# Spreading a routing row with TensorE and re-ordering the side work of a two-layer expert MLP kernel

## The chip, the cores and the metric

The kernel runs on one core of one Trainium2 chip. The metric is the device time of that core in microseconds (us), median of the runs. Five engines work in parallel, each in its own program order and held back only by semaphores: TensorE (PE in the profile; its weight loads are PEld), VectorE (DVE), ScalarE (ACT), GpSimd (POOL) and SyncE (SP, which here only issues DMAs).

## The reference

Eight sequences `x[b]` of 256 positions and 128 features pass two residual blocks. Row `cond[b]` (8 numbers) picks the experts of both.

```python
# block 0: one expert of 8, hidden 256, chosen by argmax(cond[b])
up, gate = x @ W_up[e].T + b_up[e], x @ W_gate[e].T + b_gate[e]
x = x + (silu(up) * gate) @ W_down[e].T + b_down[e]
# block 1: top 2 of 8 experts, hidden 512, weights from a softmax over cond[b]; and one shared expert
mlp(x, g, u, d) = (gelu(x @ g) * (x @ u)) @ d
x = x + w[b,0] * mlp(x, expert 0) + w[b,1] * mlp(x, expert 1) + mlp(x, shared)
```

Everything is float32.

## The kernel before

**Arithmetic.** For accuracy each float32 operand of most matmuls is split into a rounded part (`_hi`, type fp32r) and a rest (`_lo`), and a product is three matmuls of 128x256: hi by hi, lo by hi, hi by lo (lines 742, 743, 746). ScalarE rounds the weights (a CAST, `round_*`), GpSimd subtracts to get the rest (`rest_*`). The first two sequences' block 0 is done in plain float32 matmuls, each of which the profile counts as two instructions (lines 765, 774, 786).

**Stages.** Block 1 of a sequence b is six steps s: two for the shared expert (k = 0), two for each chosen one (k = 1, 2). A step has an up/gate part `up1` (12 matmuls) and a down part `down1` (6). TensorE runs `up1` two steps ahead of `down1`, and beside step 1 and step 5 of sequence b it does block 0 of sequence b + 2 (`up0`, 12 matmuls, and `down0`, 6). The other engines follow the same loop over steps, each with its own list of side work (`W0_AT`, `W1_AT`, `X_AT` and the like say at which step). No planner orders it: the order in which each engine's function is written is the order in which it runs.

**Start.** SyncE loads `route_sb` (cond, 8 rows), then `cond_sb` (cond spread by the DMA over 128 partitions), then the first piece of the shared weights. VectorE takes the argmax of `route_sb` (`top_i`); SyncE reads it and issues the expert loads: `load0_first` (the first sequence's block 0 weights, line 282), then the others. TensorE first runs 12 matmuls on constants (`keep_warm`, line 887), waits for line 282's load, and does `up0_first(0)`, `gate0_first_rows(0)`, `down0_first(0)`, the same for sequence 1, and enters block 1. From `cond_sb` VectorE computes the two mixing weights of each sequence (lines 575 to 603), with one Exp on ScalarE in between (line 541).

**Pieces named by the prediction.** The shared weights come in three pieces, those of the first expert 1 as `W1_FIRST` 0 and 1 of 512 columns and a down piece. `rest_shared(1)` is at first VectorE's (line 583). `sigmoid(1)` on GpSimd (line 378) follows ScalarE's `half_tanh(1)` (line 468), and VectorE's `silu(1)` (line 616) follows it. TensorE's third `up1` (expert 1, first half) needs `rest_w1_first(0)` of GpSimd (line 357), its fifth (expert 2) needs `rest_w1(2, 0)` (line 351), and `up0(3)` needs the first piece of `rest_w0(3, ...)` (line 339). `down1` of a step needs `rest_h` of VectorE (line 679), which needs ScalarE's `round_h` (line 488).

Of the kernel before, what the change touches and what calls it, by code (L numbers as in the profile page):

```python
# [21 lines left out]
E, TOP_K = 8, 2  # L22
# [41 lines left out]
W1_AT = {0: (2, 1, 0), 3: (1, 0, 1), 4: (2, 0, 1), 5: (1, 1, 1)}  # L64
X_AT = 2
X_PIECES = ((0, AHEAD), (AHEAD, AHEAD + 2), (AHEAD + 2, B))
WARM = 12
WEIGHTS_PAD, MOVING_PAD = 120, 48


def program(nc, x_t, cond, w0_packed, w1_packed, shared_packed, out_t):
    ctx = ExitStack()
    with ctx:
        def sb(name, shape, dt=F32):
            return ctx.enter_context(nc.sbuf_tensor(name, shape, dt))
# [4 lines left out]
        def sem(name):  # L80
            return ctx.enter_context(nc.semaphore(name))


        cond_sb = sb("cond_sb", [P, B, E])
        top_v = sb("top_v", [P, B, E])
        route_sb = sb("route_sb", [B, E])
        route_v = sb("route_v", [B, E])
# [51 lines left out]
        out1_ps = ps("out1_ps")  # L139
        up0_ps, gate0_ps = ps("up0_ps"), ps("gate0_ps")  # L140
        out0_ps = up0_ps

        def loaded(b, odd):

# [85 lines left out]
        y_done = sem("y_done")  # L230
        stored = sem("stored")
        cond_loaded = sem("cond_loaded")
        route_loaded = sem("route_loaded")
        route_v_done = sem("route_v_done")

# [4 lines left out]
        def x_piece(n):  # L240

            lo, hi = X_PIECES[n]
            return x_t[lo * S * P:hi * S * P].rearrange("(p s) -> p s", p=P)
# [10 lines left out]
        @block.sync  # L254
        def _(sp):
            sp.dma_start(route_sb[:, :], cond.rearrange("(b e) -> b e", e=E)).then_inc(route_loaded, 16)
            sp.dma_start(cond_sb[:, :, :].rearrange("p b e -> p (b e)"),
                         cond.partition_broadcast(P)).then_inc(cond_loaded, 16)

            def load_shared(n):  # L260
                lo, hi = SHARED_PIECES[n]
# [70 lines left out]
        def _(pool):  # L332
# [53 lines left out]
            def layer1(b, odd, first=False, with0=True, last=False, residual=True):  # L386

                pieces = b * len(W1_AT) + len(W1_AT) - 1
                for s in range(STEPS):
                    if first and s == 1:  # L390
                        rest_w1(*W1_AT[0][:2], pieces, 0)
                    elif s in W1_AT and not (first and s == 0):
                        k, n, ahead = W1_AT[s]
                        if not ahead or not last:
                            rest_w1(k, n, pieces + sorted(W1_AT).index(s), (odd + ahead) % 2)
                    if s in W0_AT and with0 and not (first and s == 0):
                        rest_w0(b + AHEAD, W0_AT[s])
                    if s == BIAS_AT and with0 and not first:
                        halve_bias(b + AHEAD)
                    if s == X_LO_AT and residual:  # L400
                        rest_x1(b + 1)
                    if s == SIGMOID_AT and with0 and not first:
                        sigmoid(b + AHEAD)
                    if s == X_AT and b + AHEAD + 1 < B:
                        rest_x(b + AHEAD + 1)

            rest_shared(0)
            halve_bias(1)
            pool.wait_ge(shared_split[1], 1)
            sigmoid(1)  # L410
            rest_w1_first(0)
            rest_shared(2)
# [9 lines left out]

        @block.scalar
        def _(act):
            act.dma_start(x[:, 0:AHEAD * S], x_piece(0)).then_inc(x_loaded[0], 16)

            def round_x(b):
# [108 lines left out]
                nc.scalar.copy(w1_hi[0][:, lo:hi], w1_raw[0][0][:, lo:hi]).then_inc(shared_hi_done[n], 1)  # L536


            round_shared(0)
            act.wait_ge(top_d_done, 1)  # L540
            nc.scalar.activation(top_e[:, :, :], top_d[:, :, :], ACT.Exp).then_inc(top_e_done, 1)
            act.wait_ge(zeroed, 1)
            nc.scalar.activation(table_out[:, 0:1], table_in[:, :], ACT.Silu)
            silu(0)
            nc.scalar.activation(table_out[:, 1:2], table_in[:, :], ACT.Gelu_apprx_tanh)
            round_shared(1)
            half_tanh(1)
            round_w1_first(0)
            round_shared(2)
            gelu(0, 0)  # L550
            round_w1_first(1)
# [6 lines left out]
        def _(dve):  # L558
# [7 lines left out]
            def step(ins):  # L566

                ins.then_inc(route_step, 1)
                steps[0] += 1
                dve.wait_ge(route_step, steps[0])  # L570


            dve.wait_ge(cond_loaded, 16)
            for b in range(B - 1):
                nc.vector.max(top_v[:, b, :], cond_sb[:, b, :])
            step(nc.vector.max(top_v[:, B - 1, :], cond_sb[:, B - 1, :]))
            nc.vector.tensor_tensor(top_d[:, :, :], top_v[:, :, :], top_v[:, :, 0:1].to_broadcast([P, B, E]),
                                    ALU.subtract).then_inc(top_d_done, 1)

            def rest_shared(n):  # L580
                lo, hi = SHARED_PIECES[n]
                dve.wait_ge(shared_hi_done[n], 1)
                nc.vector.tensor_tensor(w1_lo[0][:, lo:hi], w1_raw[0][0][:, lo:hi], w1_hi[0][:, lo:hi].bitcast(F32),
                                        ALU.subtract).then_inc(shared_split[n], 1)

            def softmax_sum():
                dve.wait_ge(top_e_done, 1)
# [98 lines left out]
            def layer1(b, odd, first=False, residual=True, with0=True, last=False):  # L686

                for s in range(STEPS):
                    if last and s == STEPS - 2:
                        rest_h(b * STEPS + s, s)  # L690
                        product(b * STEPS + s + 1, b, s + 1, HALF)
                    elif last and s == STEPS - 1:
                        rest_h(b * STEPS + s, s, HALF)
                    elif first and s in (0, SILU_AT):
                        rest_h(b * STEPS + s, s)
                        product(b * STEPS + s + 1, b, s + 1)
                    else:
                        if s < STEPS - 1:
                            product(b * STEPS + s + 1, b, s + 1)
                        else:  # L700
                            product((b + 1) * STEPS, b + 1, 0)
                        rest_h(b * STEPS + s, s)
                    if first and s == 0:
                        rest_x(AHEAD)
                    if s == 0 and not first:
                        residual1(b - 1)
                    if residual:
                        if s == (X_HI_AT if first else RESIDUAL_AT):
                            residual0(b + 1)
                    if first and s == TANH_AT:  # L710
                        sigmoid(AHEAD)
                        silu(AHEAD)
                    if with0:
                        if s == SILU_AT and not first:
                            silu(b + AHEAD)
                        if s == PRODUCT_AT:
                            product0(b + AHEAD)
                        if s == REST_AT:
                            rest_h0(b + AHEAD)
# [5 lines left out]
            residual0(0)  # L725
            round_x1(0)
            rest_x1(0)
            rest_shared(1)
            silu(1)
            product(0, 0, 0)  # L730
            product0(1)
# [7 lines left out]
        def _(pe):  # L739
# [142 lines left out]
            def keep_warm(n):  # L882
# [3 lines left out]
                for _ in range(n):  # L886
                    nc.tensor.matmul(out1_ps[:, :], ones_w, ones_m, start=True, stop=True)

            keep_warm(WARM)
            pe.wait_ge(x_loaded[0], 16)  # L890
            up0_first(0)
# [54 lines left out]
```

## Time and profile before

| | us |
|---|---|
| median of 3 runs | 128.1 (127.71 to 128.27) |
| the profiled execution's own time | 128.25 |
| its span, first to last instruction | 126.4 |

Busy share of the span: PE 96%, PEld 92%, ACT 80%, DVE 71%, POOL 69%. The DMA engines are busy for the first third and thin out after it. A duration of a PE row is longer than the distance to the next row's start, as matmuls overlap in the pipeline: the distance from start to start is what a matmul costs.

### The profile page before, as it was taken

The page shows a single profiled execution, that of the slowest core. Times are in us where ns is not written, and L with a number is a line of the kernel's source. Part 1 is how long each engine was busy: PE and PEld are TensorE (multiplying, and loading weights), DVE is VectorE, ACT ScalarE, POOL GpSimd, SP SyncE. Part 2 cuts the span into 40 slices and gives each one's busy share as a digit, 9 for nine tenths or more (in the row PEclk, how much of TensorE's full clock was granted, in tenths as well). Part 3 has the DMA queues.
Part 4 walks back from the last instruction along what each step waited for, and adds up shares of the span by engine and source line. Part 5 has one row for each costly group of instructions (what it writes and reads, how often), then busy time and mean ns, then how long its engine had stood idle before and what let it go on. Part 6 is the DMA issues. An engine that isn't in the chain of part 4 may idle for free.

```text
span 126.4 us, 2834 instructions
## 1 busy us (share of the span) xinstructions
PE 121.7 (96%) x1008; PEld 116.7 (92%) x1008; DVE 90.2 (71%) x176; ACT 100.5 (80%) x187; POOL 87.1 (69%) x76
## 2 busy tenths in 40 slices
PE   7969999999999999999999999999999999999991
PEld 2259999999999999999999999999999999999991
DVE  1375895997729974798739974698639975758591
ACT  4388999998679977998779977998769966985660
POOL 0121999999977995699587995699566971597000
PEclk9999999999999999999999999999999999999999
DMA  3789998495495029700783029300780010001001
GB/s 89 209 253 342 424 418 352 134 309 198 132 339 196 0 71 341 258 0 0 265 278 127 0 48 350 150 0 5 243 296 0 5 44 3 0 0 42 5 0 42
DMA packets 5934, 18.85 MB, mean 149 GB/s; under 512 B 800, under 2 KB 1952, under 8 KB 5920
## 3 DMA queue, kind: packets, MB, share of 16 engines
q1 hardware_dynamic: 5776, 18.41, 41.5%
q10 hardware_dynamic: 144, 0.26, 0.8%
q8 instruction: 8, 0.13, 0.5%
q14 instruction: 6, 0.05, 0.1%
HBM read 17.62 MB, written 1.05 MB: 148 GB/s over the span
## 4 chain that ended last, share of the span: by engine, by line
PE 91%; DMA 4%; DVE 1%; ACT 1%; SPq 1%; issue 1%; ACTq 0%
PE up_ps L742 11%; PE up_ps L746 11%; PE up_ps L743 11%; PE gate_ps L746 10%; PE gate_ps L742 10%; PE gate_ps L743 10%; PE out_ps L746 9%; PE out_ps L742 9%; PE out_ps L743 9%; DMA w_raw<-w 3%; PE up_ps L765 1%; DMA route_sb<-cond 1%; PE out_ps L786 1%; PE up_ps L786 1%; PE gate_ps L774 1%; ACT silu L460 1%
## 5 line engine op out<-in xcount | busy, mean ns | idle before, releaser
L351 POOL TENSOR_TENSOR w_lo<-w_raw,w_hi 128x512 fp32r<-128x512 f32 (+1 forms) x31 | 56.5, 1844 | 10.4 <-ACT w_hi L452 10.2
L663 DVE SCALAR_TENSOR_TENSOR up_ps<-gelu_h,mix,up_ps 128x512 f32<-128x512 f32 x31 | 23.4, 754 | 23.4 <-PE up_ps L746 22.4
L481 ACT ACTIVATE gelu_h<-gate_ps 128x512 f32<-128x512 f32 (+1 forms) x49 | 28.9, 592 | 10.3 <-PE gate_ps L746 10.1
L742 PE MATMUL up_ps<-x_hi,w_hi 128*128 128x256 f32 x107 | 29.6, 277 | 0.0
L743 PE MATMUL gate_ps<-x_hi,w_lo 128*128 128x256 f32 x107 | 29.5, 276 | 0.0
L746 PE MATMUL gate_ps<-x_lo,w_hi 128*128 128x256 f32 x107 | 29.5, 276 | 0.0
L742 PE MATMUL gate_ps<-x_hi,w_hi 128*128 128x256 f32 x107 | 29.5, 276 | 0.0
L743 PE MATMUL up_ps<-x_hi,w_lo 128*128 128x256 f32 x107 | 29.5, 276 | 0.0
L746 PE MATMUL up_ps<-x_lo,w_hi 128*128 128x256 f32 x107 | 29.5, 276 | 0.0
L679 DVE TENSOR_TENSOR h_lo<-up_ps,h_hi 128x512 fp32r<-128x512 f32 x42 | 28.7, 684 | 0.1
L452 ACT CAST w_hi<-w_raw 128x512 fp32r<-128x512 f32 (+1 forms) x31 | 26.0, 841 | 2.1 <-PE out_ps L746 2.1
L488 ACT CAST h_hi<-up_ps 128x512 fp32r<-128x512 f32 x42 | 24.5, 583 | 0.5 <-DVE up_ps L663 0.4
L746 PE MATMUL out_ps<-h_lo,w_hi 128*128 128x256 f32 x86 | 23.9, 278 | 0.0
L743 PE MATMUL out_ps<-h_hi,w_lo 128*128 128x256 f32 x86 | 23.7, 276 | 0.0
L742 PE MATMUL out_ps<-h_hi,w_hi 128*128 128x256 f32 x86 | 23.7, 276 | 0.0
L742 PEld LDWEIGHTS up_ps<-x_hi,w_hi 128*128 128x128 f32 x107 | 20.1, 188 | 0.1
L743 PEld LDWEIGHTS up_ps<-x_hi,w_lo 128*128 128x128 f32 x107 | 20.1, 188 | 0.0
L746 PEld LDWEIGHTS up_ps<-x_lo,w_hi 128*128 128x128 f32 x107 | 20.1, 188 | 0.0
L746 PEld LDWEIGHTS gate_ps<-x_lo,w_hi 128*128 128x128 f32 x107 | 20.1, 188 | 0.0
L742 PEld LDWEIGHTS gate_ps<-x_hi,w_hi 128*128 128x128 f32 x107 | 20.1, 188 | 0.0
L743 PEld LDWEIGHTS gate_ps<-x_hi,w_lo 128*128 128x128 f32 x107 | 20.1, 188 | 0.0
L746 PEld LDWEIGHTS out_ps<-h_lo,w_hi 128*128 128x128 f32 x86 | 16.1, 188 | 0.1
(100 smaller groups left out, 196.0 us busy)
## 6 DMA issues: line engine op xcount, KB each, us to landing
w_raw<-w SPq DMA_DIRECT2D x15, 768.0 KB, 4.8
w_raw<-w SPq DMA_DIRECT2D x7, 386.5 KB, 5.6
out_t<-x SPq DMA_DIRECT2D x8, 128.0 KB, 4.3
w_raw<-shared SPq DMA_DIRECT2D x3, 256.0 KB, 5.0
w_raw<-w SPq DMA_DIRECT2D x1, 512.0 KB, 6.4
x<-x_t SPq DMA_DIRECT2D x1, 512.0 KB, 7.9
w_raw<-w SPq DMA_DIRECT2D x1, 258.5 KB, 3.3
x<-x_t ACTq DMA_DIRECT2D x1, 256.0 KB, 2.8
```

The lines of the kernel that those rows point to most:

```text
L351: nc.gpsimd.tensor_tensor(w1_lo[k][:, lo:hi], w1_raw[k][odd][:, lo:hi], w1_hi[k][:, lo:hi].bitcast(F32), ALU.subtract).then_inc(w1_split[k ...
L452: nc.scalar.copy(w1_hi[k][:, lo:hi], w1_raw[k][odd][:, lo:hi]).then_inc(w1_hi_done, 1)
L460: nc.scalar.activation(chunk(silu0[b], c), up0_at(b, c), ACT.Silu, bias=bias0(b, c)).then_inc(silu0_first, 1)
L481: nc.scalar.activation(gelu_h[s % H_RING][:, cols], gate1_ps[s % GATE_RING][:, cols], ACT.Gelu_apprx_tanh).then_inc(gelu_done, 1)
L488: nc.scalar.copy(h_hi[slot(n)][:, cols], h_at(s, parts)[:, cols]).then_inc(h_hi_done, 1)
L663: ins = nc.vector.scalar_tensor_tensor(h_at(s, parts)[:, cols], gelu_h[r][:, cols], mix[:, bass.ds(b * TOP_K + k - 1, 1)], up, ALU.mult, A ...
L679: nc.vector.tensor_tensor(h_lo[r][:, cols], h_at(s, parts)[:, cols], h_hi[r][:, cols].bitcast(F32), ALU.subtract).then_inc(h_lo_done, 1)
L742: nc.tensor.matmul(out, w_hi, m_hi, start=start, stop=False)
L743: nc.tensor.matmul(out, w_lo, m_hi, start=False, stop=False)
L746: return nc.tensor.matmul(out, w_hi, m_lo, start=False, stop=stop)
L765: last = nc.tensor.matmul(up0_at(b, c), raw0(b)[:, cols], row(x, b), start=True, stop=True)
L786: last = nc.tensor.matmul(out0_at(b), raw0(b)[:, cols], chunk(h0_at(b), c), start=c == 0, stop=c == C0 - 1)
```

## The change

The spread of cond over the partitions: one row of 64 numbers is loaded on ScalarE's queue, and TensorE multiplies it by a column of ones into PSUM (`spread_cond`), with 4 of the constant matmuls ahead of it and 7 behind; VectorE's `max` reads it there. On ScalarE, Exp comes ahead of `round_shared(0)`, and `round_w1_first(0)` ahead of `half_tanh(1)`. `rest_shared(1)` goes from VectorE to GpSimd, ahead of `sigmoid(1)`. In the loop, GpSimd does `rest_w0` ahead of `rest_w1` in step 0. In the first sequence VectorE does `rest_x(2)` in step 1 behind `residual0(1)`, not in step 0, and `silu(2)` in step 3 behind the product, not in step 2.

```diff
-WARM = 12
+WARM_BEFORE, WARM = 4, 7
-        cond_sb = sb("cond_sb", [P, B, E])
+        cond_row = sb("cond_row", [1, B * E])
+        cond_ps = gate1_ps[1]
@@ sync
-            sp.dma_start(cond_sb[:, :, :].rearrange("p b e -> p (b e)"),
-                         cond.partition_broadcast(P)).then_inc(cond_loaded, 16)
@@ gpsimd, layer1
                     if first and s == 1:
                         rest_w1(*W1_AT[0][:2], pieces, 0)
-                    elif s in W1_AT and not (first and s == 0):
+                    if s in W0_AT and with0 and not (first and s == 0):
+                        rest_w0(b + AHEAD, W0_AT[s])
+                    if s in W1_AT and not (first and s < 2):
                         k, n, ahead = W1_AT[s]
                         if not ahead or not last:
                             rest_w1(k, n, pieces + sorted(W1_AT).index(s), (odd + ahead) % 2)
-                    if s in W0_AT and with0 and not (first and s == 0):
-                        rest_w0(b + AHEAD, W0_AT[s])
@@ gpsimd, start
             halve_bias(1)
-            pool.wait_ge(shared_split[1], 1)
+            rest_shared(1)
             sigmoid(1)
@@ scalar
+            act.dma_start(cond_row[:, :], cond.rearrange("(o n) -> o n", o=1)).then_inc(cond_loaded, 16)
             act.dma_start(x[:, 0:AHEAD * S], x_piece(0)).then_inc(x_loaded[0], 16)
...
-            round_shared(0)
             act.wait_ge(top_d_done, 1)
             nc.scalar.activation(top_e[:, :, :], top_d[:, :, :], ACT.Exp).then_inc(top_e_done, 1)
+            round_shared(0)
...
             round_shared(1)
+            round_w1_first(0)
             half_tanh(1)
-            round_w1_first(0)
@@ vector
-            dve.wait_ge(cond_loaded, 16)
+            dve.wait_ge(cond_spread, 1)
             for b in range(B - 1):
-                nc.vector.max(top_v[:, b, :], cond_sb[:, b, :])
+                nc.vector.max(top_v[:, b, :], cond_ps[:, b * E:(b + 1) * E])
...
-                    if first and s == 0:
-                        rest_x(AHEAD)
...
+                    if first and s == X_HI_AT:
+                        rest_x(AHEAD)
                     if first and s == TANH_AT:
                         sigmoid(AHEAD)
-                        silu(AHEAD)
                     if with0:
-                        if s == SILU_AT and not first:
+                        if s == SILU_AT:
                             silu(b + AHEAD)
...
-            rest_shared(1)
             silu(1)
@@ tensor
+            def spread_cond():
+                pe.wait_ge(cond_loaded, 16)
+                nc.tensor.matmul(cond_ps[:, 0:B * E], nc.const_aps.tensor(1.0, (1, P), F32), cond_row[:, :],
+                                 start=True, stop=True).then_inc(cond_spread, 1)
+
+            keep_warm(WARM_BEFORE)
+            spread_cond()
             keep_warm(WARM)
```

## Rows read from the trace of the kernel before

**Rows 1.** The page: span, and the chain that ended last by engine.
```profile
span 126.4 us, 2834 instructions
...
PE 91%; DMA 4%; DVE 1%; ACT 1%; SPq 1%; issue 1%; ACTq 0%
```

**Rows 2.** Windows: stretch, busy us of each engine (instructions), clock, DMA share, GB/s.
```profile
34.00:124.00 90.00, 89.74 (x788) 89.41 (x786) 66.41 (x118) 72.56 (x136) 63.81 (x53) 1.00 0.32 110
```

**Rows 3.** The chain in order of time, first 10 us: start, us, what.
```profile
0.73 1.35 DMA route_sb<-cond
...
3.49 3.34 DMA w_raw<-w
```

**Rows 4.** Timeline of PE: start us, us, instruction [idle before].
```profile
0.76 5.28 PE L887 MATMUL out_ps<-const-bfloat16-1.0 128*128 128x512 bf16 x12 [0.76 <-PEq L939]
6.96 0.67 PE L765 MATMUL up_ps<-x,w_raw 128*128 128x256 f32 x2 [0.92 <-DMA w_raw<-w]
...
14.65 0.28 PE L742 MATMUL gate_ps<-x_hi,w_hi 128*128 128x256 f32 x1
...
20.99 0.28 PE L742 MATMUL gate_ps<-x_hi,w_hi 128*128 128x256 f32 x1
...
26.47 0.28 PE L742 MATMUL out_ps<-h_hi,w_hi 128*128 128x256 f32 x1
...
33.84 0.28 PE L746 MATMUL out_ps<-h_lo,w_hi 128*128 128x256 f32 x1
34.05 0.39 PE L742 MATMUL up_ps<-x_hi,w_hi 128*128 128x256 f32 x1
```

**Rows 5.** Timeline of SyncE's queue, start.
```profile
1.20 0.37 SPq L257 DMA_DIRECT2D cond_sb<-cond  x1
1.62 0.42 SPq L262 DMA_DIRECT2D w_raw<-shared  x1
...
6.15 0.33 SPq L297 DMA_DIRECT2D w_raw<-w  x1
```

**Rows 6.** DMA issues: what, queue, count, KB each, us to landing.
```profile
x<-x_t ACTq DMA_DIRECT2D x1, 256.0 KB, 2.8
w_raw<-w SPq DMA_DIRECT2D x1, 256.0 KB, 5.1
...
cond_sb<-cond SPq DMA_DIRECT2D x1, 32.0 KB, 3.3
```

**Rows 7.** Timeline of ACT, start.
```profile
7.22 0.20 ACT L543 ACTIVATE table_out<-table_in 128x1 f32<-128x1 f32 x1
...
10.54 0.62 ACT L536 CAST w_hi<-w_raw 128x512 fp32r<-128x512 f32 x1 [0.45 <-DMA w_raw<-shared]
11.31 0.84 ACT L468 ACTIVATE tanh<-up_ps,half_bup 128x256 f32<-128x256 f32 x2
```

**Rows 8.** Timeline of POOL.
```profile
12.35 0.63 POOL L378 TENSOR_SCALAR sigmoid<-tanh 128x512 f32<-128x512 f32 x1 [2.45 <-DVE w_lo L583]
12.93 1.31 POOL L357 TENSOR_TENSOR w_lo<-w_raw,w_hi 128x512 fp32r<-128x512 f32 x1
...
18.30 2.42 POOL L351 TENSOR_TENSOR w_lo<-w_raw,w_hi 128x1024 fp32r<-128x1024 f32 x1
...
32.70 1.29 POOL L339 TENSOR_TENSOR w_lo<-w_raw,w_hi 128x512 fp32r<-128x512 f32 x1
```

**Rows 9.** Timeline of DVE.
```profile
4.51 0.58 DVE L575 MAX8 top_v<-cond_sb 128x8 f32<-128x8 f32 x7 [1.99 <-DMA cond_sb<-cond]
...
11.58 0.69 DVE L583 TENSOR_TENSOR w_lo<-w_raw,w_hi 128x512 fp32r<-128x512 f32 x1
...
22.29 0.88 DVE L616 SCALAR_TENSOR_TENSOR silu<-up_ps,w_raw,sigmoid 128x256 f32<-128x256 f32 x2
...
24.61 0.76 DVE L663 SCALAR_TENSOR_TENSOR up_ps<-gelu_h,mix,up_ps 128x512 f32<-128x512 f32 x1 [0.19 <-PE up_ps L746]
25.28 0.69 DVE L679 TENSOR_TENSOR h_lo<-up_ps,h_hi 128x512 fp32r<-128x512 f32 x1
```

More of the change, by code:

```diff
@@ L232, in program @@
         cond_loaded = sem("cond_loaded")
+        cond_spread = sem("cond_spread")
         route_loaded = sem("route_loaded")
@@ L570, in step @@
                 dve.wait_ge(route_step, steps[0])
-            dve.wait_ge(cond_loaded, 16)
+            dve.wait_ge(cond_spread, 1)
             for b in range(B - 1):
-                nc.vector.max(top_v[:, b, :], cond_sb[:, b, :])
-            step(nc.vector.max(top_v[:, B - 1, :], cond_sb[:, B - 1, :]))
+                nc.vector.max(top_v[:, b, :], cond_ps[:, b * E:(b + 1) * E])
+            step(nc.vector.max(top_v[:, B - 1, :], cond_ps[:, (B - 1) * E:B * E]))
             nc.vector.tensor_tensor(top_d[:, :, :], top_v[:, :, :], top_v[:, :, 0:1].to_broadcast([P, B, E]),
                                     ALU.subtract).then_inc(top_d_done, 1)
[L580 to L584, printed above, removed]
             def softmax_sum():
```

## The prediction

> **What bounds the kernel now.** I read the page first: the chain that ended last is 91% TensorE, and DMA is the only other share of note, 4% [rows 1]. Then the windows: from 34 to 124 us TensorE is busy 89.74 of 90.00 us, with 788 matmuls, so one costs 0.114 us, and no other engine is above 72.56 [rows 2]. The reader is to see that the loop is TensorE's own length. No edit takes a matmul out of it, so the change can win only in two places: ahead of the stream, and in the few spots where TensorE waits inside it.
>
> For the first I read the chain in order of time: `route_sb` lands 1.35 us after its issue, the argmax and SyncE's register work follow, and at 3.49 SyncE issues the first expert load, which takes 3.34 us and lands at 6.83 [rows 3]. TensorE's first real matmul starts at 6.96 after 0.92 us idle [rows 4]. From there TensorE is nearly gapless, so a load that lands d earlier moves the whole kernel by d, if nobody else is late. For the second I read TensorE's timeline: between the matmuls at 33.84 and 34.05 lie 0.21 us instead of 0.11 [rows 4]. The second is `up0(3)`, whose `w0_lo` GpSimd finishes at 32.70 + 1.29 = 33.99 [rows 8]. That is a stall of 0.10 us.
>
> **The spread of cond.** It removes one DMA issue from SyncE's queue: the shared weights are issued at 1.62 behind cond's issue at 1.20 [rows 5], so they go 0.42 us earlier. The expert load doesn't: it waits for `route_sb`, whose place is unchanged. What it can gain is an emptier queue: the 32 KB of cond in rows of 256 bytes take 3.3 us to land, more than the 256 KB of x, 2.8 us [rows 6]. Bounds for d: 0 if the load was never behind cond; 3.34 - 2.8 = 0.54 if it becomes as quick as x, which had its queue to itself. I take 0.3, the middle, as it shares the queue with the shared weights either way.
>
> Added on ScalarE's queue: one issue of cond's row ahead of that of x. x lands some 0.4 us later, at 0.72 + 0.4 + 2.8 = 3.9, three us before it is used, so it costs nothing. On TensorE: the row should land like `route_sb`, about 2.1. Four constant matmuls at 5.28 / 12 = 0.44 us end at 0.76 + 1.76 = 2.5 [rows 4], so the wait hardly holds. The 64-column matmul is an eighth of a 512-column one: 0.06 us by columns, 0.44 at most if it costs a whole one. Then seven more: 2.5 + 0.1 to 0.4 + 3.1 = 5.7 to 6.0, ahead of the load's landing in each case (6.83 - 0.54 = 6.3). Behind this wait on TensorE are only those seven.
>
> VectorE's eight `max` then start at about 3.0 in place of 4.51 [rows 9]. Reading PSUM instead of SBUF could double their 0.58 us and still be early. The mixing weights come some 1.5 us earlier, but nobody waits for them: their user is `product(2)` at about 17 us.
>
> **ScalarE's start.** Exp ahead of `round_shared(0)` lets the Silu table load, and the small activation behind it (7.22 to 7.42 [rows 7]), come earlier with the shared weights, about 0.4 us. That pays nothing by itself: `silu(0)` can't start before TensorE's `up0_first`. It is the cover for d, since with 7.42 kept an expert load more than about 0.3 us earlier would have found ScalarE busy.
>
> **The second shared piece to GpSimd and the order of ScalarE.** VectorE loses 0.69 us at 11.58 [rows 9]; GpSimd gains about 1.30, by its 512-column piece at 12.93 (1.31 [rows 8]). GpSimd was idle there for 2.45 us [rows 8]: from ScalarE's cast, 10.54 + 0.62 = 11.16 [rows 7], it runs to 12.46, beside where `sigmoid(1)` began before, 12.35. What decides is ScalarE: `round_w1_first(0)` now stands ahead of the tanh and waits for the load issued at 6.15 with 5.1 us to landing, 11.25 [rows 5, 6]. Cast 0.62, tanh 0.84, less 0.10 by which ScalarE's instructions overlap (my estimate): 12.61, and the sigmoid would be 0.28 late against 12.35. How much earlier does that load land? Bounds 0 and 0.42 (the whole of the issue freed). I take 0.18: an eighth of what 256 KB adds to the smallest load, (2.8 - 1.35) / 8 [rows 3, 6]. So GpSimd's row from here on is 0.28 - 0.18 = 0.10 late.
>
> Who waits for GpSimd: TensorE's third `up1` at 14.65, of which the piece is done at 12.93 + 1.31 = 14.24, slack 0.41; the fifth at 20.99, its piece done at 18.30 + 2.42 = 20.72, slack 0.27 [rows 4, 8]. Of each slack 0.05 goes to the semaphore and the start, an estimate from 33.99 to 34.05. With GpSimd 0.10 late, the fifth leaves 0.27 - 0.05 - 0.10 = 0.12: TensorE can be 0.12 early and no more. At the bound of 0 for the load it is -0.06 (a stall of 0.06); at 0.42 it is 0.36.
>
> **VectorE's side work in the first sequence.** `rest_x(2)` moves by one step; it is now due before `up0(2)` at about 19.6, and VectorE idles 1 us there: nothing. `silu(2)`, 0.88 us [rows 9], moves from ahead of `rest_h(3)` to between `product(4)` and `product(5)`, where VectorE idled only 0.19. The two instructions that it leaves come forward, but they wait for ScalarE's `round_h(3)`; bounds 0 and 0.79, and I take 0.1, since ScalarE has hardly a gap there. So `product(5)` starts 0.88 - 0.08 (overlap) - 0.19 - 0.1 = 0.5 late, at 25.1, and `rest_h(4)` ends near 25.28 + 0.69 + 0.45 = 26.4. TensorE wants it at 26.47 [rows 4]: slack 0.07, where it had been 0.50. This is the tightest place of the changed kernel: a TensorE that comes more than 0.07 early waits there, however early it started.
>
> **`rest_w0` ahead of `rest_w1` on GpSimd.** It is ready one piece of 1.29 us sooner, at 32.7 instead of 33.99, and the stall of 0.10 at 34.05 goes. The piece that it passes (line 351, down weights of expert 2) is late by 1.3 and is due only four steps later, over 7 us. Next late there: nothing that I see.
>
> **The sum.** d = 0.30 at the start, capped to 0.12 by GpSimd and to 0.07 by VectorE; plus 0.10 from the stall: 0.17 us. Profiled: 128.25 - 0.17 = 128.08. The median of the runs shown is 0.15 below the profiled execution, so 127.93, said as 127.9. A measurement of this kernel tells about 0.5%, 0.64 us, from no change; this is inside.
>
> **Rivals.** (a) The load of the start was really held by cond's small packets, all loads come 0.4 to 0.6 us earlier, and ScalarE and GpSimd move along, so the caps move too: gain 0.54 + 0.10 = 0.64, 127.5; with more than that it would be measurably faster. For it: 3.3 us for 32 KB. Against: ScalarE is full from 12 us on, and waits for a landing as late as 13.5.
> (b) The clock. The constants ran at 512 / 440 = 1.16 columns per ns, the 1.2 GHz level, all twelve of them, though the page prints a granted clock of 1.00; the loop runs 256 / 114 = 2.2, the 2.4 level [rows 2, 4]. So the rise came after twelve constants, and the trace doesn't say how much of them it needed. The change takes one away and puts a wait among the others. Each us of TensorE work at the lower level costs 0.5 us. If the rise misses the first 3 us of the plain matmuls (bounds 1 and 5), the cost is 1.5: 129.4, slower. It decides as soon as the rise comes later than 6.7. Against: the last constant still ends within 0.2 us of where it did.
> The Trainium skill, in "TensorE: Matmul & The Clock Gate", section "What's actually happening", has the array throttled to half by default and released by activity; by that rule fewer constants can only delay the rise. The twelve slow constants agree with it.
> (c) The thin slacks break: cond makes no difference to the loads (the bounds of 0), GpSimd is 0.28 late, `rest_h(4)` comes 0.2 to 0.4 late: stalls of 0.06 + 0.3, less 0.10: 128.1 + 0.3 = 128.4.
>
> **Chances.** Forecast 0.58, (a) 0.15, (b) 0.12, (c) 0.15. Faster by over 0.64 us needs (a) at its far end or more: 0.11. Slower needs (b), or (c) at three times its size: 0.16. No measurable change: 0.73. The range takes in (a) to 0.7 below and (c) to 0.7 above, and leaves out (b): 127.3 to 128.8.
>
> **What would show it.** Right: first plain matmul at 6.5 to 6.8; the tanh of sequence 1 behind the cast of w1's first piece; the third `up1` at 14.5 to 14.6; an idle TensorE of 0.1 to 0.3 us in all between 20 and 27 us; no gap at `up0(3)`. Wrong: a first matmul at 6.96 (d = 0); plain matmuls at twice their distance (b); the loop from 34 to 124 us with more or less than 0.114 us a matmul, which no step here accounts for.

## The result and the profile after

| | before | after |
|---|---|---|
| median of the 4 runs of each, us | 127.99 (127.71 to 128.27) | 130.12 (129.83 to 131.56) |
| profiled execution, its own time, us | 128.25 | 129.87 |
| its span, us | 126.4 | 128.0 |

The medians are 2.13 us apart; over all runs the ratio is 1.0189, 95% interval 1.0108 to 1.0269. The change makes the kernel some 1.9% slower, clear of noise. The prediction said 127.9 and no measurable change, range 127.3 to 128.8. It was wrong, in direction too. The two profiled executions differ by 1.62 us, and the reading below is of those.

The page of after, its span and the chain that ended last by engine [rows 1]:

```profile
span 128.0 us, 2836 instructions
...
PE 89%; DMA 3%; DVE 3%; issue 2%; ACT 1%; SPq 1%; ACTq 0%
```

TensorE has 2 points less of the chain, VectorE 2 more, and "issue", time for which the profile shows no releaser, 1 more. Neither VectorE nor "issue" was in the sum.

TensorE's timeline of after [rows 4]: the start, the first block of sequence 0 in block 1, and `up0(2)`.

```profile
2.56 0.69 PE L885 MATMUL gate_ps<-cond_row,const-float32-1.0 1*128 1x64 f32 x2
3.17 3.17 PE L880 MATMUL out_ps<-const-bfloat16-1.0 128*128 128x512 bf16 x7
6.69 0.67 PE L758 MATMUL up_ps<-x,w_raw 128*128 128x256 f32 x2 [0.35 <-DMA w_raw<-w]
...
11.99 0.28 PE L746 MATMUL up_ps<-x_hi,w_lo 128*128 128x256 f32 x1
12.39 0.39 PE L749 MATMUL gate_ps<-x_lo,w_hi 128*128 128x256 f32 x1
...
19.65 0.28 PE L739 MATMUL out_ps<-h_lo,w_hi 128*128 128x256 f32 x1
21.11 0.36 PE L735 MATMUL up_ps<-x_hi,w_hi 128*128 128x256 f32 x1 [1.18 <-issue]
```

The start came as forecast: the first plain matmul at 6.69, 0.28 us earlier than 6.96. It is lost at 12.39, 0.40 us from start to start instead of 0.11 (0.29 of wait, and the next matmul comes 0.11 late too), and far more is lost at 21.11, 1.46 us after the matmul before it. The profile puts the second gap down to "issue". The code tells what TensorE waits for: 12.39 is the first matmul that needs `x1_lo` of sequence 0 (line 749, after the wait for `x1_lo_done`), and 21.11 is `up0(2)`, which needs `x_lo` of sequence 2 (`x_first_lo`). VectorE makes both. Its timeline in after [rows 9]:

```profile
10.96 1.38 DVE L647 TENSOR_TENSOR x_lo<-x,x_hi 128x256 fp32r<-128x256 f32 x1
...
18.07 0.47 DVE L638 SCALAR_TENSOR_TENSOR x<-up_ps,w_raw,x 128x256 f32<-128x256 f32 x1
18.46 2.55 DVE L667 TENSOR_TENSOR x_lo<-x,x_hi 128x256 fp32r<-128x256 f32 x1
```

Both subtractions are of 128x256 numbers. Before, the one took 0.43 us and the other 0.54; now 1.38 and 2.55. They ran into GpSimd's work; its timeline in after [rows 8]:

```profile
10.75 1.31 POOL L345 TENSOR_TENSOR w_lo<-w_raw,w_hi 128x512 fp32r<-128x512 f32 x1 [1.04 <-ACT w_hi L537]
12.16 0.66 POOL L378 TENSOR_SCALAR sigmoid<-tanh 128x512 f32<-128x512 f32 x1
...
16.73 1.29 POOL L339 TENSOR_TENSOR w_lo<-w_raw,w_hi 128x512 fp32r<-128x512 f32 x1
18.35 3.80 POOL L351 TENSOR_TENSOR w_lo<-w_raw,w_hi 128x1024 fp32r<-128x1024 f32 x2 [0.33 <-ACT w_hi L453]
```

GpSimd's instruction at 10.75 ends at 12.06, VectorE's at 10.96 + 1.38 = 12.34: 0.28 later. The first of the two at 18.35 takes 2.38 and ends at 20.73 (the next starts at 20.69); VectorE's ends at 18.46 + 2.55 = 21.01: 0.28 later again. The neighbour at 18.07, which reads PSUM, takes its 0.47. Those two equal distances are the lead that the experiments follow.

Where the 1.62 us lie, from the starts of the same matmuls in both timelines: start -0.28; the wait at 12.39 with its restart +0.40; the wait at 21.11 +1.36; its restart, wide spacing of the matmuls (0.118 instead of 0.113 us) and a small wait at 28.2, together +0.35; the stall at `up0(3)` gone, -0.19 (idle and restart, about half each). Sum 1.64, and from 36 us to the end the two run in step within 0.02.

### The profile page after: what moved, and what is told of

Read it like the earlier page. It is cut to its first block, busy times and chain, and to the rows that moved or that the text cites. A ratio compares the mean times of both kernels' runs of the same rounds, so it can differ in the third digit from the quotient of the medians.

```text
span 128.0 us, 2836 instructions
## 1 busy us (share of the span) xinstructions
PE 122.6 (96%) x1009; PEld 117.3 (92%) x1009; DVE 92.9 (73%) x175; ACT 100.9 (79%) x187; POOL 88.5 (69%) x77
## 4 chain that ended last, share of the span: by engine, by line
PE 89%; DMA 3%; DVE 3%; issue 2%; ACT 1%; SPq 1%; ACTq 0%
PE up_ps L735 11%; PE up_ps L736 11%; PE up_ps L739 11%; PE gate_ps L736 10%; PE gate_ps L735 9%; PE gate_ps L739 9%; PE out_ps L739 9%; PE out_ps L735 9%; PE out_ps L736 9%; DMA w_raw<-w 2%; DMA route_sb<-cond 1%; DVE x_lo L647 1%; PE out_ps L779 1%; PE up_ps L779 1%; ACT silu L461 1%
## 5 line engine op out<-in xcount | busy, mean ns | idle before, releaser
L351 POOL TENSOR_TENSOR w_lo<-w_raw,w_hi 128x512 fp32r<-128x512 f32 (+1 forms) x31 | 56.5, 1844 | 10.8 <-ACT w_hi L453 10.8
L339 POOL TENSOR_TENSOR w_lo<-w_raw,w_hi 128x512 fp32r<-128x512 f32 (+1 forms) x12 | 12.3, 1028 | 7.6 <-ACT w_hi L444 7.6
## 6 DMA issues: line engine op xcount, KB each, us to landing
out_t<-x SPq DMA_DIRECT2D x8, 128.0 KB, 4.4
```

The source lines that it names most:

```text
L339: nc.gpsimd.tensor_tensor(w0_lo[:, cols], raw0(b)[:, lo:hi], w0_hi[:, cols].bitcast(F32), ALU.subtract).then_inc(w0_lo_done, 1)
L351: nc.gpsimd.tensor_tensor(w1_lo[k][:, lo:hi], w1_raw[k][odd][:, lo:hi], w1_hi[k][:, lo:hi].bitcast(F32), ALU.subtract).then_inc(w1_split[k ...
```

## The experiments

Theory P: a VectorE instruction that reads both inputs from SBUF waits until the GpSimd instruction that is running ends. Rivals: Q, memory contention with ScalarE's and the DMAs' work makes `x_lo` slow; R, the loss is a slower clock or matmul spacing. Medians of before measured beside the runs are 128.11 (a_restx to d_three), 128.00 (e_onlyx to g_swap) and 128.16 (k_apart to n_best). A ratio is over all runs of both kernels and differs a little from that of the medians.

**a_restx: after, with `rest_x(2)` back in step 0.**

```diff
+                    if first and s == 0:
+                        rest_x(AHEAD)
...
-                    if first and s == X_HI_AT:
-                        rest_x(AHEAD)
```

> After, with rest_x(2) put back to step 0. Theory P (a VectorE instruction with two SBUF inputs waits for the GpSimd instruction that is running, and ends 0.28 us behind it): the 2.55 us x_lo at 18.46 goes; the new one starts near 16.6, where GpSimd goes from a 1.30 us piece (end 16.59) to the 0.21 us bias to the 1.29 us piece of w0 (16.73 to 18.02), so it takes 0.5 us or, if it just misses, 1.7 us. PE's 1.36 us stall at up0(2) goes, and with it most of the 0.27 us of slow matmuls behind it; the 0.40 us at x1_lo stays. Span 126.3 to 126.5, or up to 127.3 if it misses. Rival Q (memory contention with ScalarE and DMA makes x_lo slow wherever it stands): x_lo stays at 2 us or more and the span near 128. Rival R (the loss is a slower clock or matmul spacing that the new TensorE start brings): the spacing of 0.118 us stays, gain under 0.3.

Measured 129.04 (ratio to before 1.0045, interval 1.0007 to 1.0083), against 130.12 for after. VectorE's `x_lo` takes 0.42 us at 16.85 and `up0(2)` is not late. Here VectorE came first: the GpSimd piece of w0 at 16.98 takes 1.45 us instead of 1.29. The span, 127.3, is longer than the 126.4 that I expected. Part is a stall at 26.95 (0.19 with its restart) and wide spacing behind it to 44 us (0.60), which is experiment d_three's and o_apart_a's matter. Part is the start, which the expectation left out:

```profile
6.61 1.00 PE L758 MATMUL up_ps<-x,w_raw 128*128 128x256 f32 x2 [0.26 <-DMA w_raw<-w]
7.45 0.60 PE L758 MATMUL gate_ps<-x,w_raw 128*128 128x256 f32 x2
```

This pair takes 0.84 us from start to start, in after 0.51 (6.69 to 7.20): its first matmul still ran at the 1.2 GHz level. Of the 0.36 that TensorE starts ahead of before, 0.33 are gone by 7.5 us. That is rival (b) of the prediction, at a fifth of its price.

**b_shared: after, with `rest_shared(1)` back on VectorE.**

```diff
@@ gpsimd
-            rest_shared(1)
+            pool.wait_ge(shared_split[1], 1)
@@ vector
...
             rest_x1(0)
+            rest_shared(1)
             silu(1)
```

> After, with rest_shared(1) back on VectorE. P: GpSimd is idle at 10.96, so x1_lo takes 0.43 us and not 1.38, TensorE's wait of 0.40 us at 12.39 goes and TensorE is 0.28 ahead of before up to 19; rest_x(2) at 18.4 still meets the 2.4 us piece (from about 18.3) and ends with it + 0.28, near 21.0, so the gain is given back there: span 127.9 to 128.1. Q: no difference. A chain of dependencies without the port: 0.40 less, 127.6.

Measured 130.04 (1.0114, 1.0029 to 1.0199). VectorE's timeline of this kernel:

```profile
10.85 0.43 DVE L653 TENSOR_TENSOR x_lo<-x,x_hi 128x256 fp32r<-128x256 f32 x1
...
18.23 2.60 DVE L673 TENSOR_TENSOR x_lo<-x,x_hi 128x256 fp32r<-128x256 f32 x1
```

The first is back to 0.43 with GpSimd idle, and TensorE is 0.38 ahead of before at the start and still 0.16 at 19.6 us. The second is slow as in after and eats the gain whole, as P said.

**c_both: both put back.** The edits of a_restx and b_shared together.

> After, with both put back (rest_x(2) in step 0, rest_shared(1) on VectorE). P: no VectorE instruction of two SBUF inputs on TensorE's path meets a long GpSimd one: 0.28 from the start kept, less 0.2 for silu(2) in step 3, plus 0.19 at up0(3): span 126.35 - 0.28 + 0.2 - 0.19 = 126.1, against 126.4 of before and 128.0 of after. Q and R: 127.5 to 128.

Measured 128.33 (127.74 to 129.0; ratio 0.9999, interval 0.9959 to 1.0039). 1.8 us of the change's 2.1 went with two moved subtractions, one of VectorE and one onto GpSimd. Q and R had expected spans of 127.5 to 128, so they are not the main cause. It isn't as fast as expected: the profiled span is 127.0, not 126.1; where that lies is read under d_three.

**d_three: as c_both, and `silu(2)` back in step 2.**

```diff
                         sigmoid(AHEAD)
+                        silu(AHEAD)
                     if with0:
-                        if s == SILU_AT:
+                        if s == SILU_AT and not first:
```

> As c_both and silu(2) back in step 2 too; what is left of the change is the spread by TensorE, the order of Exp and of round_w1_first(0), and rest_w0 first. P: 126.35 - 0.28 - 0.19 = 125.9, 0.2 less than c_both if my step on silu(2) (rest_h(4) ready at 26.4 against TensorE's 26.47) was right; equal to c_both if it was not.

Measured 127.71 (127.45 to 128.53; 0.9969, 0.993 to 1.0008), 0.6 less than c_both; the profiled spans are 125.5 and 127.0. TensorE's timeline of c_both at the fifth `up1` and at `down1` of step 4, and VectorE's ahead of the latter:

```profile
20.46 0.28 PE L746 MATMUL gate_ps<-x_lo,w_hi 128*128 128x256 f32 x1
20.91 0.38 PE L742 MATMUL gate_ps<-x_hi,w_hi 128*128 128x256 f32 x1 [0.17 <-POOL w_lo L351]
...
26.40 0.28 PE L746 MATMUL up_ps<-x_lo,w_hi 128*128 128x256 f32 x1
26.64 0.36 PE L742 MATMUL out_ps<-h_hi,w_hi 128*128 128x256 f32 x1
```

```profile
24.36 0.87 DVE L617 SCALAR_TENSOR_TENSOR silu<-up_ps,w_raw,sigmoid 128x256 f32<-128x256 f32 x2
25.15 0.75 DVE L664 SCALAR_TENSOR_TENSOR up_ps<-gelu_h,mix,up_ps 128x512 f32<-128x512 f32 x1
25.80 0.68 DVE L680 TENSOR_TENSOR h_lo<-up_ps,h_hi 128x512 fp32r<-128x512 f32 x1
```

VectorE's `rest_h(4)` ends at 26.48, and the matmul at 26.64 is 0.24 behind the one before it instead of 0.11. The prediction had put the end at 26.4 and named this the tightest place; in d_three there is no gap there. In after itself the place cost 0.07, presumably because the 1.36 us lost at `up0(2)` had made room.

The 1.5 us between the two profiles are not all of this place. From the starts of the same matmuls: 0.22 here with the restart, and 0.60 of wide spacing behind it up to 44 us. Another 0.43 is the wait at 20.91 for `rest_w1(2, 0)`, which starts at 18.45 on GpSimd in c_both and at 17.73 in d_three. `silu(2)` comes later than that and can't be its reason; the load that ScalarE's cast of `round_w1_first(0)` awaits landed at 10.6 in c_both and at 10.2 in d_three, and a GpSimd piece met VectorE's `x_lo` (1.51 instead of 1.29 us). So the experiment shows the slack of `rest_h(4)`, but the 0.6 us between the medians is not its price alone.

**e_onlyx: before, with `rest_x(2)` moved to step 1 and nothing else.**

```diff
-                    if first and s == 0:
-                        rest_x(AHEAD)
...
+                    if first and s == X_HI_AT:
+                        rest_x(AHEAD)
```

> Before, with rest_x(2) moved to step 1 and nothing else. P: it starts near 18.6, inside GpSimd's 2.42 us piece (18.30 to 20.72), and ends at 21.0; up0(2), due at 19.63, starts at about 21.1, so the span is 126.35 + 1.36 + 0.27 = 128.0, the loss of the change from one line. Q: x_lo takes 0.5 us and the span stays at 126.4, since ScalarE's and the DMAs' work there is that of before.

Measured 129.29 (ratio 1.0062, interval 1.0029 to 1.0094). VectorE, GpSimd and TensorE of this kernel:

```profile
18.36 2.55 DVE L672 TENSOR_TENSOR x_lo<-x,x_hi 128x256 fp32r<-128x256 f32 x1
...
18.26 2.38 POOL L351 TENSOR_TENSOR w_lo<-w_raw,w_hi 128x1024 fp32r<-128x1024 f32 x1
...
21.02 0.35 PE L742 MATMUL up_ps<-x_hi,w_hi 128*128 128x256 f32 x1 [1.18 <-issue]
```

One moved line costs 1.44 us of the profiled execution, and 1.29 in the medians. 18.26 + 2.38 + 0.28 = 20.92, and VectorE ends at 20.91. Of the ten runs, seven lie between 129.2 and 130.0 and three at 128.1 to 128.6. GpSimd came first here by only 0.10 us, so I take it that in the three VectorE did; none of those was traced.

**f_cut: after, with GpSimd's 1024-column piece cut into four.**

```diff
-            rest_w1(2, 0, 1, 0)
+            pool.wait_ge(w1_hi_done, 1)
+            for i in range(4):
+                part = slice(i * DOWN1 // 4, (i + 1) * DOWN1 // 4)
+                ins = nc.gpsimd.tensor_tensor(w1_lo[2][:, part], w1_raw[2][0][:, part], w1_hi[2][:, part].bitcast(F32),
+                                              ALU.subtract)
+            ins.then_inc(w1_split[2][0], 1)
```

> After, with the 1024-column piece of GpSimd that lies over rest_x(2) cut into four of 256 columns (same work). P: rest_x(2) waits only for the quarter that runs, 0.6 to 0.7 us + 0.28, and ends at 19.3 to 19.7 instead of 21.0; up0(2) starts 1.1 to 1.4 us earlier. GpSimd pays 4 x 0.72 - 2.42 = 0.4 us and may hold up1 of step 4 by 0.2: span 126.8 to 127.3. If it waited for GpSimd's whole queue or for memory and not for one instruction: no difference, 128.

Measured 129.17 (1.0066, 1.0037 to 1.0096). VectorE, and GpSimd's quarter:

```profile
18.97 0.96 DVE L672 TENSOR_TENSOR x_lo<-x,x_hi 128x256 fp32r<-128x256 f32 x1
...
18.90 0.74 POOL L419 TENSOR_TENSOR w_lo<-w_raw,w_hi 128x256 fp32r<-128x256 f32 x1
```

The quarter ends at 19.64, and 19.64 + 0.28 = 19.92 is VectorE's end within 0.01. So it waits for one instruction and not for the queue. The time misses my 126.8 to 127.3 (these were spans; the profiled one is 128.1): matmuls at 15.07 and 21.97 come 0.58 and 0.54 after the ones before them, as pieces of GpSimd came later, and the spacing is wide from 27.7 to 45 us. The gap at 15.07 is not the cut's doing: the load that `round_w1_first(0)` awaits landed at 11.7 in this execution (10.7 in after), ScalarE's tanh stands behind that cast, and GpSimd's sigmoid began at 13.13 instead of 12.16.

**g_swap: after, with `rest_x(2)` in step 1 ahead of `residual0(1)`.**

```diff
+                    if first and s == X_HI_AT:
+                        rest_x(AHEAD)
                     if residual:
                         if s == (X_HI_AT if first else RESIDUAL_AT):
                             residual0(b + 1)
-                    if first and s == X_HI_AT:
-                        rest_x(AHEAD)
```

> After, with rest_x(2) in step 1 as there but ahead of residual0(1). P: it starts at 18.07 between two GpSimd instructions (one ends at 18.02, the next starts at 18.35), takes 0.43 us, and the 1.36 us stall goes with an edit that moves it by 0.4 us: span 126.3 to 126.7. If being in step 1 is what costs (its place in the order): no difference, 128.

Measured 128.89 (1.0061, 1.0036 to 1.0087), 1.2 under after. `x_lo` starts at 17.83 and takes 0.66: it met the last of a piece that ends at 18.21 and is done at 18.49, 0.28 later. `up0(2)` isn't late. A shift of 0.6 us in VectorE's order decides 1.9 us of its duration. The span, 127.2, is over my 126.3 to 126.7: waits for GpSimd's pieces at 14.32 and 20.81 (0.18 and 0.13 with their restarts), that of c_both at 26.78 (0.45) and the wide spacing behind it.

**h_probe: before, with a tail behind the last residual.** VectorE runs seven kinds of 128x256 instruction alone and twice beside GpSimd.

```diff
@@ gpsimd, at the end
+            for i, target in enumerate(targets):
+                ins = nc.gpsimd.tensor_tensor(target[:, 0:DOWN1], w1_raw[0][0][:, 0:DOWN1],
+                                              w1_hi[0][:, 0:DOWN1].bitcast(F32), ALU.subtract)
...
@@ vector, probe(n)
+                nc.vector.tensor_tensor(outs[0], in_s, in_t, ALU.subtract)
+                nc.vector.tensor_tensor(outs[1], ps_s, in_t, ALU.subtract)
+                nc.vector.tensor_copy(outs[2], in_s)
+                nc.vector.tensor_copy(outs[3], ps_s)
+                nc.vector.tensor_scalar(outs[4], in_s, 0.5, 0.5, ALU.mult, ALU.add)
+                nc.vector.tensor_scalar(outs[5], ps_s, 0.5, 0.5, ALU.mult, ALU.add)
+                nc.vector.scalar_tensor_tensor(outs[6], ps_s, 0.5, in_t, ALU.add, ALU.mult)
```

> Before, with a tail behind the last residual: VectorE runs seven kinds of 128x256 f32 instruction alone, and then twice while GpSimd runs seven 1024-column subtractions of SBUF (about 2.4 us each). P: slow while GpSimd runs (to its end + 0.28 us): the subtraction of two SBUF inputs, and the tensor_scalar of SBUF, as sigmoid(2) at 23.03 showed; as quick as alone: everything with an input in PSUM. The copy SBUF to SBUF is open: 0.30 us alone is two elements a cycle, so I expect it with the slow ones. If contention were of memory, all would slow by a like share.

The tail adds about 20 us, so the time itself (147.69) is of no use. VectorE's timeline (`silu` and `sigmoid` are in SBUF, `gate_ps` is in PSUM), first alone:

```profile
125.55 0.41 DVE L749 TENSOR_TENSOR w_raw<-silu,sigmoid 128x256 f32<-128x256 f32 x1
125.88 0.42 DVE L750 TENSOR_TENSOR w_raw<-gate_ps,sigmoid 128x256 f32<-128x256 f32 x1
126.22 0.28 DVE L751 COPY w_raw<-silu 128x256 f32<-128x256 f32 x1
...
126.75 0.28 DVE L753 TENSOR_SCALAR w_raw<-silu 128x256 f32<-128x256 f32 x1
...
130.28 2.47 DVE L749 TENSOR_TENSOR w_raw<-silu,sigmoid 128x256 f32<-128x256 f32 x1 [2.58 <-POOL w_lo L426]
132.68 0.41 DVE L750 TENSOR_TENSOR w_raw<-gate_ps,sigmoid 128x256 f32<-128x256 f32 x1
133.02 2.09 DVE L751 COPY w_raw<-silu 128x256 f32<-128x256 f32 x1
...
135.36 2.10 DVE L753 TENSOR_SCALAR w_raw<-silu 128x256 f32<-128x256 f32 x1
...
127.84 7.11 POOL L426 TENSOR_TENSOR w_lo<-w_raw,w_hi 128x1024 fp32r<-128x1024 f32 x3 [10.37 <-DVE w_raw L755]
134.92 9.57 POOL L426 TENSOR_TENSOR w_raw<-w_raw,w_hi 128x1024 f32<-128x1024 f32 x4
```

The first four lines are alone, the next with GpSimd's seven subtractions of 2.3 to 2.5 us running. Two SBUF inputs: 0.41 becomes 2.47. An SBUF copy or `tensor_scalar`, quick alone (0.28): 2.09. An input in PSUM: 0.41 as alone. This is P by itself, in the kinds that I expected (the copy I had left open, and expected with the slow ones). The second round shows the same (1.78, 2.10, 2.10 against 0.41). The subtraction again ends 0.28 after the GpSimd instruction that it met, the copy and `tensor_scalar` 0.15 after theirs.

The Trainium skill states this in "SBUF — State Buffer", section "Who interferes with whom": "A DVE instruction with two SBUF inputs contends with a GpSimd instruction that reads SBUF", the pair of ports is locked for the whole instruction, and the later one fully blocks; copies and `tensor_scalar` in their fast mode count among the blockers. Every row above agrees with it. I hadn't used it in the prediction.

**k_apart: c_both, with step 6 added to the steps whose h parts lie apart.**

```diff
-APART = (0, 3, 11, 23, 35)
+APART = (0, 3, 6, 11, 23, 35)
```

> c_both, with step 6 (the first of sequence 1) added to the steps whose h parts lie in the buffer apart. In c_both TensorE's matmuls stand 0.118 us apart instead of 0.1133 from its stall at 26.6 us to the next such step at 43 us, some 140 matmuls, 0.6 us. Theory S (after a stall of one kind the spacing stays wide until the moving operand comes from another place in SBUF, as at such a step): the wide spacing ends at step 6, near 30.6 us, and the profiled span is 0.4 to 0.5 us shorter than c_both's at an equal stall. Rival (it ends by time, or by the wait at up0(3)): wide spacing up to 43 us as in c_both, no gain.

Measured 128.17 (0.999, 0.9954 to 1.0026), span 126.2. Inconclusive on its question: the stall came (26.40), but the matmuls behind it stood 0.1133 apart from the third on, before step 6 was reached. **o_apart_a** and **q_apart_b** put the same edit on a_restx and b_shared.

> a_restx with step 6 added to the steps whose h parts lie apart; one look at the spacing. k_apart told nothing: its stall at 26.4 us was not followed by the wide spacing at all (0.1133 from the third matmul on). Theory S: where the stall near 27 us is followed by 0.118 us (in five of seven profiles it was), it ends at step 6, near 31 us, and not at step 11, near 43. Rival: it lasts to step 11, or ends by itself elsewhere. If no wide spacing follows, this run tells nothing either.

> b_shared with the same edit, as a second look: b_shared has a stall near 28 us that was followed by 0.118 us up to 44 us. Theory S: it ends at step 6, near 32 us.

These are one execution each (129.50 and 130.31, before beside them 128.67), and serve for the spacing alone. In o_apart_a the spacing is 0.118 from the stall at 27.74 to 32.8, where step 6's down part begins, and 0.1133 after it; in q_apart_b from 28.5 to 33.5, likewise step 6's. In a_restx and b_shared it lasts to 44.0 and 45.0, the down part of step 11. Windows of TensorE, 35 to 42 us, a_restx and then o_apart_a (columns as in rows 2):

```profile
35.00:42.00 7.00, 7.00 (x62) 7.00 (x61) 4.81 (x10) 5.81 (x11) 5.54 (x6) 1.00 0.71 250
```

```profile
35.00:42.00 7.00, 7.00 (x64) 7.00 (x63) 4.86 (x9) 6.08 (x12) 4.87 (x5) 1.00 0.72 267
```

Both are 100% busy at a clock of 1.00, and one does two matmuls less. Theory S holds in both executions: the wide state ends where the moving operand comes from the buffer apart. In after it ends likewise at the down part of step 3 (26.13 to 26.85), which is in that list.

**l_spread: before, with the spread by TensorE and Exp first, and nothing else of the change.** (The diff is the sync, tensor and cond parts of the change's, and Exp's move.)

> Before, with the spread of cond by TensorE and Exp ahead of round_shared(0), and nothing else of the change. First plain matmul 0.3 to 0.55 us earlier than 6.96, all of it kept to the end (no GpSimd work is added): span 125.8 to 126.1; the stall at up0(3) stays or grows to 0.5, as TensorE now comes earlier to the same w0_lo at 34.0: then 126.2. If w0 first in the loop is what lets the early start through, this kernel is 0.2 to 0.4 slower than n_best.

Measured 128.02 (1.0001, 0.997 to 1.0032): by the medians alone the earlier start gains nothing. Span 126.1. The first plain matmul is at 6.55, 0.41 ahead, kept to 33 us; then `up0(3)`:

```profile
33.44 0.28 PE L747 MATMUL out_ps<-h_lo,w_hi 128*128 128x256 f32 x1
33.81 0.38 PE L743 MATMUL up_ps<-x_hi,w_hi 128*128 128x256 f32 x1
```

0.37 us instead of the 0.21 of before: TensorE comes 0.41 sooner to a `w0_lo` that is ready at 33.76, only 0.23 sooner than before's 33.99.

**m_warm3: n_best, with 2 instead of 7 constant matmuls behind the spread.**

```diff
-WARM_BEFORE, WARM = 4, 7
+WARM_BEFORE, WARM = 4, 2
```

> n_best with 2 instead of 7 constant matmuls behind the spread. Rival b of the prediction (fewer constants delay the rise of the clock, 0.5 us for each us of work at the lower level): the first plain matmuls stand 0.43 us apart instead of 0.22, all or part of the time up to 10 us, and the time is 0.5 to 2 us longer in most runs. If the constants are not what raises the clock: no difference.

Measured 129.33 (1.0098, 1.0063 to 1.0134), 1.5 more than n_best. TensorE's timeline:

```profile
6.40 1.19 PE L766 MATMUL up_ps<-x,w_raw 128*128 128x256 f32 x2 [2.19 <-DMA w_raw<-w]
7.39 1.06 PE L766 MATMUL gate_ps<-x,w_raw 128*128 128x256 f32 x2
8.24 1.06 PE L775 MATMUL gate_ps<-x,w_raw 128*128 128x256 f32 x2
```

The pairs stand 0.86 us apart, not the 0.43 of after: the 1.2 GHz level. With 2.19 us idle ahead of them TensorE stays at it until 10.8 us. So the constants do raise the clock, and rival (b)'s price of about 1.5 us is borne out. It isn't what happened in the profiled execution of after, where the first pair was already quick. When the rise comes differs from one execution to the next with the same eleven constants: in c_both they stand 0.22 us apart from 4.55 us on, in after 0.43 to the last, and in a_restx the first plain matmul is still slow. One of the four runs of after (131.56, mean granted clock 0.987) and a few of before (129.5 to 129.8, also 0.987) fit a late rise in size; that is not shown, as none of them was traced.

**n_best: the kernel of d_three, more rounds.**

> The kernel of d_three again, beside the others and with more rounds: what is left of the change when the two moves that meet GpSimd and the one that uses up VectorE's slack are taken out. 0.4 us under before (128.0 to 127.6), as d_three was; if d_three's 127.71 was luck, nothing.

Measured 127.80 (127.42 to 129.25, 12 runs) against 128.16 (35 runs): 0.9982, 0.9953 to 1.001. With d_three that is twice 0.4 us under before in the medians, and both intervals reach just over 1. The gain is likely and not shown. Its profiled execution is at span 125.6: first plain matmul at 6.48, no stall at `up0(3)`.

## Why the prediction was wrong, by its steps

- **The bound (TensorE's stream; gains only ahead of it and in its waits): right.** It works for losses as well: each of the terms found is a wait of TensorE or its after-effect.
- **d, the earlier expert load, 0.3: the size came out, in part by luck.** The load took 2.85 us [rows 3: 3.34], 0.49 less, near the upper bound of 0.54; but it was issued at 3.70 instead of 3.49, as `route_sb` took 1.53 us to land instead of 1.35, which the sum had as unchanged. Together 0.28. In the profiles of a_restx to d_three, l_spread and n_best `route_sb` took 1.36 to 1.38 and d was 0.35 to 0.57. The 64-column matmul cost about 0.6 us from 2.56 to 3.17, over my upper bound of 0.44; the profile counts it as two instructions. `x` landed at 1.27 + 3.8 = 5.1, not 3.9. Both were hidden ahead of 6.69.
- **"`rest_x(2)` moves by one step; ... VectorE idles 1 us there: nothing": the step that failed.** I checked when the result is due and whether VectorE is free, and not what GpSimd does then. It ran into the 2.42 us piece of [rows 8] (2.38 in after), took 2.55 us instead of 0.54 and cost TensorE 1.36, plus most of the 0.35 behind it; alone on before it costs 1.44 (e_onlyx). The term that the sum put at nothing is most of the loss.
- **"GpSimd was idle there for 2.45 us" for `rest_shared(1)`: the second that failed, in the same way.** GpSimd was idle, but VectorE's `rest_x1(0)` was not, and that subtraction is on TensorE's path. 0.95 us on VectorE, 0.40 on TensorE. The sum in GpSimd's own time came out well (1.31 against 1.30).
- **ScalarE's order and GpSimd's lateness of 0.10: the mechanism held, the size didn't.** In after the awaited load landed at 10.7, 0.5 earlier than before and beyond my bound of 0.42; the sigmoid came 0.19 early, and neither `up1` had to wait for GpSimd. That is one landing: in the other profiles with this order it came between 10.1 (n_best) and 11.7 (f_cut), and where it was late, or GpSimd met VectorE, the third or fifth `up1` did wait (0.58 from start to start in f_cut, 0.44 in c_both). In d_three the load was early and TensorE kept all of its 0.57, so the cap of 0.12 is no fixed number.
- **`silu(2)` and the slack of 0.07: the path was right,** but hidden in after; in c_both `rest_h(4)` ends at 26.48, not 26.4. The sum had slipped there: it found `product(5)` 0.5 late and added 0.45; with its own 0.51 it gives 26.48 and no slack at all. The stall costs 0.22 in c_both, and the wide spacing behind it 0.60, which wasn't in the sum.
- **`rest_w0` first: right in direction.** I counted 0.10; with the restart it is 0.19. In l_spread, without it, 0.17 us of the early start is given back there.
- **The rivals:** none was it. (c) had stalls in the right part of the kernel, 0.36 against 1.76, and from another cause. (a) and (b) describe things that exist and didn't decide here: the loads did come earlier, and the clock cost 0.33 in a_restx and 1.5 in m_warm3, but nothing in the profiled execution of after.

The trace of before held the warning, in VectorE's and GpSimd's timelines:

```profile
6.43 0.69 DVE L593 TENSOR_TENSOR rw<-top_e,row_b 128x16 f32<-128x16 f32 x1
...
11.23 0.43 DVE L652 TENSOR_TENSOR x_lo<-x,x_hi 128x256 fp32r<-128x256 f32 x1
...
16.48 0.54 DVE L672 TENSOR_TENSOR x_lo<-x,x_hi 128x256 fp32r<-128x256 f32 x1
...
5.83 1.26 POOL L345 TENSOR_TENSOR w_lo<-w_raw,w_hi 128x512 fp32r<-128x512 f32 x1 [5.40 <-ACT w_hi L536]
...
15.45 1.30 POOL L357 TENSOR_TENSOR w_lo<-w_raw,w_hi 128x512 fp32r<-128x512 f32 x1
```

`rest_x(2)` took 0.54, while the same subtraction on `x1` took 0.43 with GpSimd idle: it ended at 17.02, 0.28 after GpSimd's piece that ends at 16.74. The 16-column product at 6.43 took 0.69, in after with GpSimd idle 0.17 (at 5.04). An instruction that takes two durations in one trace is asking what ran beside it.

## What to carry to other kernels

Before an elementwise instruction is moved on VectorE or GpSimd, look at both engines' timelines at the new place. If VectorE's has two inputs in SBUF, or is a copy or `tensor_scalar` from SBUF to SBUF, its duration here was the rest of GpSimd's running instruction plus nearly its own. So a short one on the critical path should not share time with GpSimd's long pieces: keep it where GpSimd is idle or cut GpSimd's piece, as far as GpSimd can afford it; with an input in PSUM it didn't wait. Whichever engine starts second pays, so a few tenths of a us in the order decide, and one profile doesn't tell what the next run will do (e_onlyx's ten runs). And a move that is free by due time and idle time of one engine has not been costed until what it shares with the others is.

## What the runs showed of the hardware that was not expected

- A 128x256 subtraction with two SBUF inputs on VectorE ends 0.28 us after the GpSimd instruction that it met (12.06 to 12.34, 20.73 to 21.01, 18.21 to 18.49, 19.64 to 19.93, 20.63 to 20.91). The 0.28 is no constant: a 128x256 copy ends 0.15 after, a 128x16 product 0.03 (7.09 to 7.12 in before). Alone these three take 0.42, 0.28 and 0.17, so each ends after GpSimd's by its own time less some 0.14. The other order holds too: the GpSimd piece that came second took 1.45 (a_restx) or 1.49 (g_swap) instead of 1.29 us.
- Not everything that reads SBUF waits: before's `tensor_reduce` and `reciprocal` with one SBUF input, at 5.94 and 6.20, took 0.22 and 0.20 us beside GpSimd's piece of 5.83 to 7.09, as in after with GpSimd idle (4.55 and 4.80).
- After some of TensorE's stalls its 256-column matmuls stand 0.118 us apart instead of 0.1133, at full granted clock and 100% busy, for up to 17 us, 0.6 us in all, until a down part reads its moving operand from the buffer apart. After other stalls of the same place it doesn't happen (k_apart at 26.40, b_shared at 20.92). What decides that is open; it wasn't tried.
- The profile labels such a wait "issue" when the releasing instruction ends just before it. The largest gap of the changed kernel had no name in the list of waits, and was found by the semaphore in the code.
